# An eight-core ViT block: a new PSUM layout, scores kept in PSUM, gates spread by DMA, and both probability halves rounded by ScalarE

### What is the reference?

```python
h = patchify(x) @ W.T + b                           # 64 images, 196 tokens, C = 192
def attn(x):                                        # 12 heads of 16
    q, k, v = split(x @ qkv_w.T); q = q * scale
    bias = take_along_axis(q @ rpe_w, bucket, 3)    # buckets 0, 1, 2, 3
    p = softmax(q @ k.T + bias)
    return (p @ v) @ proj_w.T + proj_b
def ffn(x):                                         # 8 experts, the best 2 of each token
    shared = square(relu(x @ w_fc_sh)) @ w_proj_sh
    s = sigmoid(x @ router_w.T)
    idx = top_k(s + balance_bias, 2)
    combine = one_hot(idx) * s[idx] / sum(s[idx])
    routed = sum_e combine[e] * (square(relu(x @ w1[e].T)) @ w2[e])
    return shared + routed
h = h + attn(layernorm(h))
out = h + ffn(layernorm(h))
```

### What does the change do?

The scores stay in PSUM: they go round three banks, DVE adds the bias in place there, and ACT's exponential reads them there, so ACT's copy to SBUF is gone. Two probability buffers take the place of four. The transposes of the probabilities follow one slot behind the scores, and the values two. A table made ahead of time gives the other products a ring of three banks (six near the end), and PE waits for what emptied the bank before. Both halves of the transposed probabilities are rounded by ACT, and POOL only subtracts. The gates are transposed in 16 copies to all 128 rows, and DMA spreads them into twelve SBUF tiles, where matmuls and ACT copies did it. The inverse of the softmax sum is widened by ACT and transposed, in place of a split and a selector matmul. The second products of the first three pairs run in six passes a pair, each added to h by DVE; POOL takes all expert tiles of those pairs. Each pair is stored in two halves.

```diff
-PROB_BUFS, HID_BUFS = 4, 8
+PROB_BUFS = 2
 WARMERS = 3
-VECTOR_TILES, LAST_VECTOR_TILES = (0, 6, 10), (0, 2, 4, 6, 8, 9, 11)
+COPIES = 128 // EXPERTS
+EARLY_GATES = 2
...
-PROBT_LAG, VALUE_LAG = 2, 3
...
+SCORES, PROBT, OUT = 3, 3, 4
+RING, WIDE_RING, WIDE_FROM = (5, 6, 7), (5, 6, 7, 2, 3, 4), ALL_UNITS + 3
+Y_LAST = (0, 1)
+VALUE_LAG = 2
+INV_AT, INV_LAST_AT, PROJ_AT, X2T_AT, HIDDEN_AT, LOGITS_AT, COMB_AT = 0, 1, 3, 5, 6, 7, 8
+TILES_AT = {8: (0,), 9: (1, 2), 10: (3,), 11: (4, 5), 12: (6,), 13: (7, 8), 14: (9,), 15: (10, 11)}
+GATING_LAG, SECOND_LAG = 2, 2
+VECTOR_TILES = (0, 2, 4, 6, 8, 9, 11)
+PASS_TILES = ((0, 1, 2, 3, 4), (5, 6, 7, 8), (9, 10, 11, 12, 13))
+PASSES_AT = {14: ((0, 0),), 15: ((0, 1),), 16: ((1, 0),), 17: ((1, 1),), 18: ((2, 0),), 19: ((2, 1),)}
+PASSES = 2 * len(PASS_TILES)
+LAST_SECOND_AT = {S + SECOND_LAG: tuple(SHARED + i for i in tiles) for S, tiles in TILES_AT.items()}
+LAST_SECOND_AT[min(LAST_SECOND_AT)] = (0, 1, 2)
+SLOTS = PAIRS * UNITS + max(LAST_SECOND_AT) + 1
...
+    for U in range(0, ALL_UNITS, 2):
+        use(("out", U // 2), OUT)
+    for n in range(2, HEADS_IN_ALL):
+        use(("scores", n), n % SCORES)
+    for b in range(2):
+        use(("last y", b), Y_LAST[b])
+    at = 1
+    for S in range(SLOTS):
+        ring = WIDE_RING if S >= WIDE_FROM else RING
+        for key in first_part(S) + short_part(S):
+            use(key, ring[at % len(ring)])
+            at += 1
+    return bank_of, before
...
-    return i in (LAST_VECTOR_TILES if f == PAIRS - 1 else VECTOR_TILES)
+    return f == PAIRS - 1 and i in VECTOR_TILES
...
+            elif kind == "scores":
+                engine.wait_ge(probs_ready, n[0] + 1)
...
+            def load_gates(f):
+                sp.wait_ge(combt_in, f + 1)
+                if f:
+                    sp.wait_ge(hid_by_pool, RT * f)
+                def rows_from(e, rows):
+                    return comb_t[e:128:EXPERTS, :].unsqueeze(1).to_broadcast([COPIES, rows // COPIES, PT])
+                for n in range(EXPERTS // 2):
+                    e, i = 2 * n, 3 * n
+                    sp.dma_start(gates(i), rows_from(e, 128)).then_inc(gates_in[n], 16)
+                    sp.dma_start(gates(i + 1)[0:64], rows_from(e, 64)).then_inc(gates_in[n], 16)
+                    sp.dma_start(gates(i + 1)[64:128], rows_from(e + 1, 64)).then_inc(gates_in[n], 16)
+                    sp.dma_start(gates(i + 2), rows_from(e + 1, 128)).then_inc(gates_in[n], 16)
...
-                if jt == 0 and U >= 2:
+                if U >= 2:
                     pool.wait_ge(pv_done, U - 1)
-                if jt == 1:
-                    pool.tensor_tensor(probs_th[:, U % 2, jt, :], probs_t[:, jt, :],
-                                       one[:].to_broadcast([HALF, PT]), ALU.mult).then_inc(probs_high_ready, 1)
-                    pool.wait_ge(probs_high_ready, U + 1)
                 pool.tensor_tensor(probs_tl[:, U % 2, jt, :], probs_t[:, jt, :],
                                    plain(probs_th[:, U % 2, jt, :]), ALU.subtract).then_inc(probs_low_ready, 1)
...
-            def scores_out(U):
-                for e in range(2):
-                    act.wait_ge(scores_ready, 2 * U + e + 1)
-                    if e == 0 and U >= PROB_BUFS:
-                        act.wait_ge(probst_ready, 2 * (U - PROB_BUFS + 1))
-                    nc.scalar.copy(probs[:, U % PROB_BUFS, e].rearrange("q i t -> q (i t)"),
-                                   bank[SCORE[e]][0:HALF, 0:PT]).then_inc(scores_in, 1)
             def exponentials(U, e):
                 pair, img, hp = unit(U)
+                scores = at("scores", 2 * U + e)
                 act.wait_ge(max_ready, 2 * U + e + 1)
+                if e == 0 and U >= PROB_BUFS:
+                    act.wait_ge(probst_ready, 2 * (U - PROB_BUFS + 1))
                 for half in range(2):
                     last = nc.scalar.activation(
-                        probs[:, U % PROB_BUFS, e, half, :], probs[:, U % PROB_BUFS, e, half, :], ACT.Exp,
+                        probs[:, U % PROB_BUFS, e, half, :], scores[0:HALF, half * TOKENS:(half + 1) * TOKENS], ACT.Exp,
                         bias=neg_max[:, U % PROB_BUFS, e, half:half + 1],
                         accum_out=prob_sum[:, pair % 2, 2 * img + half, 2 * hp + e:2 * hp + e + 1])
                 last.then_inc(probs_ready, 1)
...
+            def inv_widened(f):
+                act.wait_ge(inv_ready, f + 1)
+                if f:
+                    act.wait_ge(inv_spread, GROUPS * f)
+                nc.scalar.copy(inv_wide[:], inv_sum[:].unsqueeze(3).to_broadcast([HALF, TILES, HEADS, SLOT])).then_inc(inv_wide_in, 1)
...
             def probst_out(U, jt):
                 act.wait_ge(probst_ready, 2 * U + jt + 1)
-                if jt == 0:
-                    if U >= 2:
-                        act.wait_ge(pv_done, U - 1)
-                    nc.scalar.copy(probs_th[:, U % 2, jt, :], bank[PROBT][0:HALF, 0:PT])
+                if U >= 2:
+                    act.wait_ge(pv_done, U - 1)
+                nc.scalar.copy(probs_th[:, U % 2, jt, :], bank[PROBT][0:HALF, 0:PT])
...
-                act.wait_ge(gate_ready, RT * f + i + 1)
-                if RT * f + i >= 2:
-                    hidden_done(act, RT * f + i - 2)
-                nc.scalar.copy(gate[:, i % 2, :], bank[gate_bank(f, i)][:, 0:PT]).then_inc(gate_in, 1)
+                if by_vector(f, i):
+                    return
+                act.wait_ge(fc_ready, RT * f + i + 1)
+                hid_free(act, f, group_of(i))
+                nc.scalar.activation(hid[:, i, :], at("fc", f, i)[:, 0:PT], ACT.Relu).then_inc(r_ready, 1)
...
             def bias(U, e):
                 pair, img, hp = unit(U)
-                sc = probs[:, U % PROB_BUFS, e]
                 done = 2 * U + e
-                dve.wait_ge(scores_in, done + 1)
+                scores = at("scores", done)
+                dve.wait_ge(scores_ready, done + 1)
                 if hp == 0 and e == 0:
                     dve.wait_ge(v_raw_in, 2 * pair + img + 1)
                 for i, m in enumerate((2, 1, 0)):
...
                         if i:
                             dve.wait_ge(biased, 6 * done + 2 * i + half - 1)
-                        at = (2 * hp + e) * NEAR + m
+                        of = (2 * hp + e) * NEAR + m
+                        sc = scores[0:HALF, half * TOKENS + lo:half * TOKENS + hi]
                         nc.vector.scalar_tensor_tensor(
-                            out=sc[:, half, lo:hi], in0=masks[:, half, m, lo:hi],
-                            scalar=diff[:, 2 * img + half, at:at + 1], in1=sc[:, half, lo:hi],
+                            out=sc, in0=masks[:, half, m, lo:hi],
+                            scalar=diff[:, 2 * img + half, of:of + 1], in1=sc,
                             op0=ALU.mult, op1=ALU.add).then_inc(biased, 1)
             def row_max(U, e):
                 dve.wait_ge(biased, 12 * U + 6 * e + 6)
-                nc.vector.tensor_reduce(neg_max[:, U % PROB_BUFS, e, :], probs[:, U % PROB_BUFS, e], AX.X, ALU.max,
+                if U >= PROB_BUFS:
+                    dve.wait_ge(probs_ready, 2 * (U - PROB_BUFS) + e + 1)
+                nc.vector.tensor_reduce(neg_max[:, U % PROB_BUFS, e, :],
+                                        at("scores", 2 * U + e)[0:HALF, 0:PT].rearrange("q (i t) -> q i t", i=2), AX.X, ALU.max,
                                         negate=True).then_inc(max_ready, 1)
...
+            def pass_added(f, group, b):
+                rows = h[:, f, 2 * b:2 * b + 2, :]
+                dve.wait_ge(y_ready, PASSES * f + 2 * group + b + 1)
+                if group:
+                    dve.wait_ge(y_in, PASSES * f + 2 * group + b - 1)
+                last = group == len(PASS_TILES) - 1
+                if last and f:
+                    dve.wait_ge(y_stored, 2 * 16 * f)
+                nc.vector.tensor_tensor(y[:, 2 * b:2 * b + 2, :] if last else rows,
+                                        at("y", f, group, b)[0:HALF, 0:2 * C].rearrange("q (t c) -> q t c", t=2),
+                                        rows, ALU.add).then_inc(y_in, 1)
...
-                nc.tensor.matmul(bank[gate_bank(f, i)][:, 0:PT], expert_sel[:, i, :], comb_t, start=True,
-                                 stop=True).then_inc(gate_ready, 1)
...
+            def second_pass(f, group, b):
+                to = taken("y", f, group, b)
+                operands = [second_operands(f, n) for n in PASS_TILES[group]]
+                for t in (2 * b, 2 * b + 1):
+                    for i, (tile, weights) in enumerate(operands):
+                        last = nc.tensor.matmul(to[0:HALF, (t % 2) * C:(t % 2 + 1) * C], tile[:, t * HALF:(t + 1) * HALF], weights,
+                                                start=i == 0, stop=i == len(operands) - 1)
+                last.then_inc(y_ready, 1)
...
             for S in range(SLOTS):
-                p, s = divmod(S, UNITS)
```

(207 more changed lines are left out.)

522 lines of the change are left out of this document (177 added, 345 removed).

### Where does the old version spend its time?

How to read it: one execution, slowest core, us unless ns; L and a number is a source line. 1 busy time by engine, 2 the same in 40 slices (tenths; PEclk the granted TensorE clock), 3 DMA queues, 4 the chain that set the end, 5 groups by cost and what they waited for, 6 DMA issues and landing times.

```text
span 548.2 us, 7981 instructions; the slowest of 8 cores (526.6 to 548.2 us)
## 1 busy us (share of the span) xinstructions
PE 474.7 (87%) x2578; PEld 381.7 (70%) x2578; DVE 408.3 (74%) x1028; ACT 270.6 (49%) x853; POOL 266.6 (49%) x291
## 2 busy tenths in 40 slices
PE   8794967977875999997989989979968799998997
PEld 6663856855764777785968767858857578775776
DVE  1549999999999997849599998494899981533122
ACT  0146655776573664464466765454646554121111
POOL 4223866565463453364483655363756267331121
PEclk9895978985585655596988995877979599986799
DMA  7950100000000000000000000000000000000000
GB/s 227 306 204 1 45 23 23 2 1 0 1 2 0 1 1 1 0 1 1 2 1 0 2 2 22 1 1 2 0 1 1 2 22 1 1 0 23 0 1 23
DMA packets 6638, 13.00 MB, mean 24 GB/s; under 512 B 1324, under 2 KB 3472, under 8 KB 6340
## 3 DMA queue, kind: packets, MB, share of 16 engines
q1 hardware_dynamic: 6596, 12.49, 7.5%
HBM read 11.28 MB, written 1.20 MB: 23 GB/s over the span
## 4 chain that ended last, share of the span: by engine, by line
DVE 46%; PE 45%; ACT 2%; issue 2%; SPq 2%; DMA 2%; POOL 1%; DVEq 0%; ACTq 0%
DVE probs L808 30%; PE bank L1035 15%; PE bank L1257 12%; DVE neg_max L816 4%; PE bank L1139 3%; PE bank L1121 3%; DVE xn L751 3%; PE bank L1234 3%; PE bank L1171 2%; DMA x<-in_x 2%; PE bank L1104 2%; PE bank L1049 1%; SPq L377 1%; DVE stats L727 1%; PE bank L1105 1%
## 5 line engine op out<-in xcount | busy, mean ns | idle before, releaser
L808 DVE SCALAR_TENSOR_TENSOR probs<-masks,v_raw,probs 98x140 f32<-98x140 uint8 (+2 forms) x576 | 247.0, 500 | 4.5 <-ACT probs L580 4.4
L490 POOL TENSOR_TENSOR probs_tl<-probs_t,probs_th 98x392 fp32r<-98x392 f32 x96 | 101.2, 1056 | 27.8 <-ACT probs_t L605 23.9
L486 POOL TENSOR_TENSOR probs_th<-probs_t,one 98x392 fp32r<-98x392 f32 x48 | 45.9, 957 | 138.1 <-ACT probs_t L605 138.1
L1257 PE MATMUL bank<-w_out,hid 128*98 128x192 f32 (+1 forms) x448 | 103.5, 388 | 0.0
L588 ACT ACTIVATE probs<-probs,neg_max 98x196 f32<-98x196 f32 x192 | 87.6, 470 | 22.9 <-DVE neg_max L816 22.9
L1257 PEld LDWEIGHTS bank<-w_out,hid 128*98 128x98 f32 (+1 forms) x448 | 83.8, 198 | 12.7 <-issue 9.5
L1035 PE MATMUL bank<-x2t,w_fc 128*128 128x392 f32 (+1 forms) x280 | 86.8, 428 | 0.0
L1121 PE MATMUL bank<-ident,probs 98*98 98x98 f32 x384 | 61.3, 292 | 10.3 <-ACT probs_t L605 7.5
L1139 PE MATMUL bank<-probs_th,v 98*128 98x196 f32 x192 | 58.7, 333 | 13.0 <-ACT o L613 13.0
L1035 PEld LDWEIGHTS bank<-x2t,w_fc 128*128 128x128 f32 (+1 forms) x280 | 55.0, 214 | 19.6 <-issue 19.1
L605 ACT COPY probs_t<-bank 98x392 f32<-98x392 f32 x96 | 47.6, 496 | 39.7 <-PE bank L1121 39.6
(11 more groups left out here) (109 smaller groups left out, 660.7 us busy)
## 6 DMA issues: line engine op xcount, KB each, us to landing
x<-in_x SPq DMA_DIRECT2D x16, 294.0 KB, 7.4
hid<-in_w_fc SPq DMA_DIRECT2D x1, 1792.0 KB, 13.6
w_out<-in_w_out SPq DMA_DIRECT2D x1, 1344.0 KB
out<-x SPq DMA_DIRECT2D x4, 294.0 KB
probs<-in_w_qk SPq DMA_DIRECT2D x1, 768.0 KB, 8.1
w_tok<-in_w_tok SPq DMA_DIRECT2D x1, 576.0 KB, 4.2
h<-in_selectors SPq DMA_DIRECT2D x2, 168.0 KB
w_proj<-in_w_proj SPq DMA_DIRECT2D x1, 288.0 KB
```

The lines of the kernel that those rows point to most:

```text
L486: pool.tensor_tensor(probs_th[:, U % 2, jt, :], probs_t[:, jt, :], one[:].to_broadcast([HALF, PT]), ALU.mult).then_inc(probs_high_ready, 1)
L490: pool.tensor_tensor(probs_tl[:, U % 2, jt, :], probs_t[:, jt, :], plain(probs_th[:, U % 2, jt, :]), ALU.subtract).then_inc(probs_low_read ...
L808: nc.vector.scalar_tensor_tensor(out=sc[:, half, lo:hi], in0=masks[:, half, m, lo:hi], scalar=diff[:, 2 * img + half, at:at + 1], in1=sc[: ...
L1257: last = nc.tensor.matmul(bank[Y[b]][0:HALF, (t % 2) * C:(t % 2 + 1) * C], tile[:, t * HALF:(t + 1) * HALF], w_out[0:rows, j, :], start=Fa ...
```

### How fast was the old version?

| | before |
|---|---|
| time, median of 3 runs | 552.32 us (551.32 to 556.61) |
| time of the profiled execution, span of its slowest core (core 4) | 548.2 us |
| spans of the eight cores | 526.6 to 548.2 us |
| mean granted TensorE clock of core 4 | 0.795 |
| PE busy | 474.7 us (87%) |
| DVE busy | 408.3 us (74%) |
| ACT busy | 270.6 us (49%) |
| POOL busy | 266.6 us (49%) |
| chain that ended last, by engine | DVE 46%, PE 45% |

### What was predicted before the run?

The prediction took DVE and PE to bound the kernel by turns, and PE alone after the change: 451 us of PE work plus 40 us idle, 491 us at an unchanged clock, about 494 as a median, range 465 to 530.

### Did it help?

Change in run time: +7.2%.

The kernel became slower: 590.5 us (median of 4 runs, 586.44 to 590.82) against 551.82 us before (548.43 to 556.61). The ratio is 1.072, with a 95% interval of 1.062 to 1.081. The spans of the eight cores, 526.6 to 548.2 us before, are now spread from 550.1 to 588.5 us.

A forecast was written before the change was run, and what follows sets the result against it.

The forecast's parts named there:

- DVE would be relieved: Bias adds on DVE, scores in PSUM: about 280 ns each, 161 us in all; DVE loses some 86 us, no longer a bound.
- PE would lose 24 us of work, from 474.7 to 451 us: PE busy time: the gate matmuls go, 48 of 502 ns, 24 us, so 474.7 us become about 451.
- At an unchanged clock: Condition on the sum for PE: 451 + 40 = 491 us holds if the granted clock stays as before.
- Idle time of PE would fall from 73.5 to 40 us: PE's waits: of 73.5 us about 40 stay, for start, the router's chain near the end and gates by DMA.
- The way to the slower side: Bias adds in PSUM still slow beside POOL, PE waiting for each unit's chain: near 570 us; slower by over 1%: 0.06.

### Why was the prediction wrong?

The prediction was 494 us; the kernel took 590.5, against 551.8 before.

**The main cause.** The change gathered the second expert products, fp32 matmuls of mostly 128 rows, into six slots of twelve, and left six of the eight slots of a pair's expert tiles without any (for the first three of the four pairs). In those slots TensorE stood at the 1.2 GHz level on most cores although it was busy without a gap: 70.00 of 70 us at a mean granted clock of 0.54. With the second products of a pair set in every other slot the kernel took 540.5 us. With fp32 matmuls added there for two of the pairs, 39.0 us of them, whose results are overwritten, it took 561.5 us, less than the 590.5 us without them; the clock rose to 1.00 in the slots that got them and was 0.50 in those of the third pair, which got none. (The kernel before took 546.8 to 551.8 us beside these.) The second cause is the order of the score matmuls: the two heads of a unit use different rows of the array, and before they were issued back to back and ran in pairs (eight in 0.62 us; 0.98 us with both heads in the same rows). The change put other matmuls between them. With that alone undone the kernel took 571.9 us; with both undone 519.9 us, 5.4% under the kernel before. By straight lines through clock and span of the cores, an estimate, the changed kernel spans 543.3 us at a mean clock of 0.78 and the kernel before 548.5: without its lower clock the change would have gained some 5 us, and the clock took more than that.

**DVE would be relieved: right.** The prediction said that bias adds in PSUM show no influence of POOL, take 280 ns and come to 161 us, 86 less than before. Their busy time went from 247.0 to 150.7 us, 262 ns for each of the 576 (the records of neighbouring adds overlap a little, so the mean length of one is larger, 337 ns against 500), and DVE's busy time fell from 408.3 to 313.7 us. The timeline of the changed kernel on core 3, DVE and then POOL:

```profile
304.80 1.56 DVE L874 SCALAR_TENSOR_TENSOR bank<-masks,v_raw,bank 98x140 f32<-98x140 uint8 x6
```

```profile
304.22 0.88 POOL L555 TENSOR_TENSOR hid<-hid 128x392 f32<-128x392 f32 x1
305.25 1.01 POOL L559 TENSOR_TENSOR hid<-hid,late_gates 128x392 f32<-128x392 f32 x1
```

Six adds in 1.56 us, 260 ns each, while POOL is at work; with the scores in SBUF, in the kernel before, four beside POOL took 2.86 us, 715 ns each. The Trainium skill, "GPSIMD Engine Reference", section 1, puts such contention on VectorE instructions with two SBUF inputs; the trace agrees, as the adds now have one.

**PE would lose 24 us of work, from 474.7 to 451 us: this step failed.** PE was busy for 551.5 us. The prediction took out the gate matmuls, 48 of 502 ns, and left all others at their old cost. The gate matmuls did go. But the scores went from 57.4 to 119.1 us of busy time. The page of before showed it: 192 matmuls of 333 ns are 63.9 us, and the group was busy for 30.8 us, so two ran at a time; and the order in the diff sets the second head apart. Put into the old kernel alone, this order cost 11.5 us (558.35 against 546.82). Even with the heads together and the second products spread, PE was busy for 473.1 us, still 22 above the 451.

**"At an unchanged clock": this failed too, and cost more.** The sum, 451 us of work and 40 of waiting, named this condition and gave it no price. The mean clock of the slowest core went from 0.795 to 0.698. The 280 first expert products alone went from 86.8 to 104.9 us with nothing in them changed.

**Idle time of PE would fall from 73.5 to 40 us: right.** It is 37 us (588.5 - 551.5). But PE did not finish sooner for it. In the kernel before DVE was the bound in a long stretch at a low clock (from 150 to 210 us DVE was busy for 59.00 of 60 us, PE at 0.61); with DVE relieved, PE's clock sets the time there.

**The way to the slower side** was named wrongly: the prediction had it, near 570 us, by bias adds still slow in PSUM and PE waiting for each unit's chain. The kernel did end on the slower side, with DVE fast and PE hardly waiting.

**What stays open.** Why a core of the same program is at the high level in a stretch and another isn't (550.1 and 588.5 us in one execution) was not found; and which property of the second products holds the level, their fp32 form or another, was not taken apart. (From 210 to 280 us, at 0.54, the slowest core ran 37 first products of 128 rows and 392 columns, so a matmul of full height and greater length does not do it by itself.) With the second products moved, VectorE also adds them to h earlier in its slot, which wasn't run alone; the added matmuls, which leave VectorE's order as it was, raise the clock without it.

### What carries over to other kernels?

When TensorE bounds a kernel, its busy time is work divided by clock, so read the granted clock of every stretch beside the busy share, and compare cores of one execution: stretches that are fully busy at 1.2 GHz are where the order of matmuls may be worth more than their number. In this kernel, spreading the fp32 second products over the slots rather than gathering them was worth 47 to 50 us of 590; where a busy stretch stands at 1.2 GHz, that is worth a try. And where a group's busy time is less than its count times its mean, its matmuls overlap: keep such pairs next to each other when they are moved.

### What did the runs show of the hardware that was not expected?

A fully busy TensorE stayed at 1.2 GHz: in the changed kernel core 3 was busy for 70.00 of 70 us at a mean clock of 0.54. Adding 39.0 us of fp32 matmuls to such stretches raised the clock there to 1.00 and cut the time from 590.5 to 561.5 us. One program ended between 550.1 and 588.5 us on the cores of one chip, at mean clocks of 0.770 and 0.698. And eight score matmuls in two row groups took 0.62 us where eight in the same rows took 0.98 us.
